# A windowed attention block: positions, slot two's scores and the turned maxima in another order

### Which function is being tuned?

```python
h = layernorm(x, n1_w, n1_b)
win, pad_hw = window_partition(h, 14)                  # 9 windows of 14 x 14 per image, padded
q, k, v = split(win @ qkv_w + qkv_b)                   # 12 heads of 32
attn = einsum('bqc,bkc->bqk', q * 32 ** -0.5, k)
rel_h = einsum('bhwc,hkc->bhwk', r_q, rel_pos_h[coords])
rel_w = einsum('bhwc,wkc->bhwk', r_q, rel_pos_w[coords])
attn = softmax(attn + rel_h[..., None] + rel_w[..., None, :])
out = einsum('bqk,bkc->bqc', attn, v) @ proj_w + proj_b
x = x + window_unpartition(out)
return x + gelu(layernorm(x, n2_w, n2_b) @ lin1_w + lin1_b) @ lin2_w + lin2_b
```

### What does the change do?

TensorE: all five `positions` come right behind slot one's `turn_max`; slot two's scores come after them, one ahead of `k0` and one behind each part of `k0` and of the first two parts of `k1`. Slot two's `turn_max` moves from behind the first two columns of slot one to ahead of them. The three `turn_rel` move from slot two's steps 0 and 1 to slot one's steps 3, 4 and 5. ScalarE: slot two's `max_out` comes ahead of slot one's exponentials. VectorE: `rel_out` of the first bank comes ahead of `divide`, the other two stay behind it. GpSimd: `place_k` for the next group comes ahead of `place_values`. SyncE: slot two's `max_rows` come ahead of `windows_in` and `spread`.

```diff
--- before.py
+++ after.py
@@ -381,29 +381,24 @@
                 qkv(ni, ng, n, "q0", uses, lambda k: scores(i, n, range(1 + k, 2 + k)))
                 qkv(ni, ng, n, "q1", uses, lambda k: scores(i, n, range(4 + k, 5 + k)) if k < 2 else None)
                 turn_max(i, n, uses)
+                for k in (4, 0, 1, 2, 3):
+                    positions(k, n, uses)
                 scores(i, n + 1, range(1))
-                positions(4, n, uses)
-                scores(i, n + 1, range(1, 2))
-                positions(0, n, uses)
-                positions(1, n, uses)
-                scores(i, n + 1, range(2, 3))
-                positions(2, n, uses)
-                positions(3, n, uses)
-                scores(i, n + 1, range(3, 4))
-                qkv(ni, ng, n, "k0", uses, lambda k: scores(i, n + 1, range(4, 5)) if k == 1 else None)
-                qkv(ni, ng, n, "k1", uses, lambda k: scores(i, n + 1, range(5, 6)) if k == 0 else None)
+                qkv(ni, ng, n, "k0", uses, lambda k: scores(i, n + 1, range(1 + k, 2 + k)))
+                qkv(ni, ng, n, "k1", uses, lambda k: scores(i, n + 1, range(4 + k, 5 + k)) if k < 2 else None)
             else:
                 scores(i, n, range(6))
                 turn_max(i, n, uses)
                 scores(i, n + 1, range(6))
+            turn_max(i, n + 1, uses)
 
             for s in range(NU // 2):
                 columns(i, n, 2 * s)
                 columns(i, n, 2 * s + 1)
                 if s > 0:
                     values(i, n, s - 1)
-                else:
-                    turn_max(i, n + 1, uses)
+                if more and s >= 3:
+                    turn_rel(ni, ng, s - 3, n + 1, uses)
 
         def second(i, g, last, uses):
 
@@ -419,9 +414,6 @@
                     values(i, n - 1, NU // 2 - 1)
                 else:
                     values(i, n, s - 1)
-                if more and s < 2:
-                    for k in range(2 * s, min(2 * s + 2, 3)):
-                        turn_rel(ni, ng, k, n, uses)
                 if more and 1 <= s < 3:
                     for k in range(2 * s - 2, min(2 * s, 3)):
                         turn_v(k, n, uses)
@@ -554,10 +546,9 @@
             if more:
                 for name in AFTER_MAX:
                     projected(ni, ng, n, name, uses)
+            max_out(i, n + 1, uses)
             for u in range(NU):
                 exps(i, n, u)
-                if u == 1:
-                    max_out(i, n + 1, uses)
                 if u == 7:
                     values_out(i, n, 0)
             values_out(i, n, 1)
@@ -663,10 +654,10 @@
             dve.scalar_tensor_tensor(dst[:, 1, at], pa[:, use[0]], bias[:, g:g + 1], dst[:, 0, at].bitcast(F32),
                                      ALU.add, ALU.subtract).then_inc(s_pf[use[0]], 1)
 
-        def rel_out(i, g, n, uses):
+        def rel_out(i, g, n, uses, ks=range(3)):
             for z in range(2):
                 wait(dve, s_rel[z], 32 * (3 * i + g))
-            for k in range(3):
+            for k in ks:
                 use = uses(n, f"R{k}")
                 bank = full(use)
                 m, at = (4 * HALF, 4 * HALF, CUT)[k], 4 * HALF * k
@@ -725,10 +716,12 @@
                 q_k_lo(ni, ng, n, "k1", uses)
             if norm:
                 normalise(i + 1)
+            if more:
+                rel_out(ni, ng, n + 1, uses, range(1))
             if g or not first:
                 divide(pi, pg)
             if more:
-                rel_out(ni, ng, n + 1, uses)
+                rel_out(ni, ng, n + 1, uses, range(1, 3))
                 v_tiles(ni, ng, n + 1, uses)
                 if norm:
                     split_h(i + 1, uses)
@@ -825,10 +818,10 @@
                 rest_out(ni, ng, uses(n, "T4"))
             if g == 1 and not last:
                 rstd(i + 1)
-            place_values(i, n)
             if more:
                 k1 = uses(n, "k1")
                 place_k(ni, 2 * ng, ((s_pf[k1[0]], k1[1] + 1),))
+            place_values(i, n)
 
         def image(i, first, last):
             uses = Uses(i, last)
@@ -906,13 +899,13 @@
                 keep(ni, ng, n, uses)
             if g or not first:
                 sums_out(pi, pg)
+            evacuated(uses(n + 1, "M"))
+            max_rows(sp, n + 1)
             if more:
                 sp.wait_ge(s_tw, 64 * (3 * ni + ng + 1))
                 windows_in(sp, ng)
             if g or not first:
                 spread(pi, pg)
-            evacuated(uses(n + 1, "M"))
-            max_rows(sp, n + 1)
             if g or not first:
                 store(pi, pg)
             if more:
```

### What did one profiled run look like?

The page is one execution under the profiler, slowest core; times in us unless marked ns, Lnnn a source line. Parts: engine busy times, 40 slices in busy tenths (PEclk is TensorE's granted clock), DMA queues, the critical chain, the costliest instruction groups (busy, mean ns, idle before and its releaser), DMA issues. The chain is left out here.

```text
span 2367.5 us, 38130 instructions
## 1 busy us (share of the span) xinstructions
PE 2098.4 (89%) x13536; PEld 1766.4 (75%) x13536; DVE 1139.6 (48%) x2348; ACT 723.1 (31%) x1541; POOL 629.0 (27%) x1109
## 2 busy tenths in 40 slices
PE   3789898998898888898898747999999999999999
PEld 2667676776676666676676636999999999999998
DVE  6354453553453543544544316555555555555552
ACT  4234343343343343343433323111111111111111
POOL 1433433334323323324333211111111111111110
PEclk9899899999999999999999868999999999999999
DMA  2655656546556556556565432111111111111000
GB/s 81 129 130 122 138 128 131 136 116 143 120 119 139 117 120 130 134 123 143 119 136 118 112 128 95 41 41 41 40 40 40 40 40 40 40 40 40 27 28 27
DMA packets 141523, 217.19 MB, mean 92 GB/s; under 512 B 70039, under 2 KB 101251, under 8 KB 141352
## 3 DMA queue, kind: packets, MB, share of 16 engines
q1 hardware_dynamic: 103896, 145.28, 22.8%
q0 software_dynamic: 37456, 69.72, 14.9%
HBM read 69.64 MB, written 46.79 MB: 49 GB/s over the span
## 5 line engine op out<-in xcount | busy, mean ns | idle before, releaser
L692 DVE TENSOR_REDUCE Mx<-ps 98x2 f32<-98x392 f32 (+2 forms) x576 | 276.8, 521 | 279.7 <-PE ps L301 252.2
L1153 PE MATMUL pY<-W,Hd 128*128 128x384 f32 x2304 | 408.7, 335 | 0.0
L1153 PEld LDWEIGHTS pY<-W,Hd 128*128 128x128 f32 x2304 | 399.9, 188 | 1.2
L1140 PE MATMUL pH<-h2T,W 128*128 128x512 f32 x1728 | 396.3, 390 | 3.7 <-DVE h2T L1245 3.7
L238 PE MATMUL pa<-hT,Wqkv 128*128 128x512 f32 x1296 | 361.2, 414 | 34.5 <-issue 32.0
L1140 PEld LDWEIGHTS pH<-h2T,W 128*128 128x128 f32 x1728 | 325.0, 188 | 71.2 <-issue 4.1
L339 PE MATMUL pt<-Xs,Ks 128*98 128x196 f32 (+2 forms) x1920 | 251.0, 277 | 63.7 <-DMA Xs<-M 56.2
L238 PEld LDWEIGHTS pa<-hT,Wqkv 128*128 128x128 f32 x1296 | 237.7, 198 | 79.5 <-issue 38.2
L339 PEld LDWEIGHTS pt<-Xs,Ks 128*98 128x98 f32 (+2 forms) x1920 | 215.6, 180 | 107.1 <-DMA Xs<-M 62.1
L1189 ACT ACTIVATE GH<-pH,lb 128x512 f32<-128x512 f32 x192 | 132.5, 690 | 373.7 <-PE pH L1140 366.1
L516 ACT ACTIVATE P<-pt 98x392 f32<-98x392 f32 x384 | 172.4, 495 | 238.4 <-PE pt L339 236.1
(11 more groups left out here) (124 smaller groups left out, 2383.3 us busy)
## 6 DMA issues: line engine op xcount, KB each, us to landing
Ks<-K POOLq DMA_DIRECT2D x96, 256.0 KB, 5.8
Xs<-Q SPq DMA_DIRECT2D x96, 256.0 KB, 4.9
Xs<-RT SPq DMA_DIRECT2D x96, 224.0 KB
positions_windows<-TS SPq DMA_DIRECT2D x96, 165.4 KB
Ks<-K POOLq DMA_DIRECT2D x96, 128.0 KB, 6.6
AOn<-AOraw POOLq DMA_DIRECT2D x96, 128.0 KB, 3.8
R<-sums SPq DMA_DIRECT2D x24, 512.0 KB
heads_out<-AOn SPq DMA_DIRECT2D x24, 512.0 KB, 3.4
```

What stands on the lines that cost most here:

```text
L692: dve.tensor_reduce(dst, src, AX.X, ALU.max).then_inc(s_red, 1)
L1140: mm = pe.matmul(pH[:, m % 2], W1[:, a, k, 128 * m:128 * m + 128], hT[:, b, k], start=(k == 0 and (a, b) == (0, 0)), stop=(k == KB - 1 and ...
L1153: mm = pe.matmul(pY[:, j, 0:DIM], Hd[:, a, m, 128 * j:128 * j + 128], W2[:, b, m], start=(m == 0 and (a, b) == (0, 0)), stop=(m == FB - 1 ...
```

### What were the times without the change?

| | |
|---|---|
| time, median of 3 runs (lowest, highest) | 2351.83 us (2340.58, 2360.69) |
| the profiled execution: its time, span of its trace | 2369.22 us, 2367.5 us |
| granted TensorE clock, mean | 0.949 |
| TensorE matmuls (PE) busy | 2098.4 us (89%) |
| VectorE (DVE) / ScalarE (ACT) / GpSimd (POOL) busy | 48% / 31% / 27% |
| L692, VectorE's maxima: 576, mean of one | 276.8 us, 521 ns |
| stretch 600 to 800 us (stage 1): PE / DVE / ACT busy | 173.65 / 93.46 / 78.42 us |

### What happened to the run time?

New time over old: 0.9932, so faster.

| | before | after |
|---|---|---|
| time, median | 2354.03 us | 2338.57 us |
| lowest, highest (20 runs each) | 2340.58, 2369.19 | 2324.72, 2356.22 |
| span of the trace | 2367.5 us | 2338.1 us |
| granted TensorE clock, mean of the span | 0.949 | 0.963 |
| DVE / ACT / POOL busy | 48% / 31% / 27% | 49% / 31% / 27% |

The ratio is 0.9932, with a 95% interval of 0.9911 to 0.9952: 0.7% or 15.5 us faster. It lies inside the forecast range and on the other side of it than forecast (+16 us). The two traces differ by 29.4 us, more than the medians: the profiled execution of before was one of its long ones (2369.22 us), that of after lies near its median (2339.86 us).

The account below looks back on a forecast made before the run. TensorE's order was taken to set the end, busy almost throughout each of 24 serial groups. Scores 56, late reads 23 and turned v 10, minus maxima 56 and rel's rows 17, gave +16 us: about 2368 us, range 2325 to 2402.

Parts of the forecast that it names:

- the price of the gap: TensorE's wait for the rows of maxima before slot two's columns, counted at 56.2 us in all, 2.3 us a group.
- The wait for the rows of maxima goes, -56 us: Before slot two's columns: maxima turned and issued early land some 3 us before needed, so all 56.2 us goes.
- Rel's rows get more time, -17 us: Before slot two's scores: of 37.9 us waiting, about 17 us goes; part becomes waiting for q1's low part.
- Scores behind the positions are bound by VectorE's maxima, +2.4 us a group: Slot two's scores, now after all positions, end near 764.6 and delay slot one's columns: 56 us in all.
- The reads of positions come late, +23 us: windows_in, behind the maxima's issues, lands near 772.4; rel's turns need it near 771.4: 1 us a group, about 23 us.
- Turned v waits for low parts behind the division, +10 us: Evacuating rel's second and third banks waits behind the division, so turn_v may wait 0.4 us more, 10 us.
- Moving rel's turns is neutral: Moving rel's turns from slot two to slot one neither costs nor gains time: 0 us in the sum.
- The way to the other side: VectorE's maxima and late windows_in hide better, half the loss is unpaid: about 2325 us; chance of faster 0.23.

### Why the prediction missed: the clock behind the gap was not priced

The change made the kernel 0.7% faster (ratio 0.9932, 0.9911 to 0.9952; 15.5 us), and the forecast was 16 us slower, within 1%. The time stayed within 1%, but went down and not up.

**The main cause of the gain** is the clock. Before slot two's columns TensorE stood idle for the rows of maxima, 2.3 us a group and up to 3.9; in the changed kernel it does not, and it keeps its clock: slot two's mean granted clock rose from 0.90 to 0.99. TensorE's busy time in slot two fell from 15.51 to 13.24 us a group. Of this, 0.87 is rel's turns, which moved into slot one (its busy time with and without them is 10.67 and 9.80), so 1.40 us a group, 31 us in the 22 groups compared, are the same matmuls at 2.4 GHz instead of partly at 1.2. With ten matmuls put into the gap of the old kernel, and nothing else changed, slot two's clock rose to 1.00, slot two fell from 16.24 to 14.68 us and the time by 1.2% (ratio 0.9882). The rest of the group nets out in the two traces: the stretch from the first position to slot two's columns was 22.5 us and is 23.3, with rel's 0.87 us in it now, so what the gap gave there the later scores took.

**The step that failed** is the price of the gap: the forecast counted the wait for the maxima at its own length, 56 us, and the matmuls behind it at the same cost before and after. The trace of before could have told: behind a wait of 3.37 us eight matmuls of the columns took 1.65 us, and eight more, 8 us later, 0.97. With 31 us for it, +16 would have been -15, beside -15.5 measured, but that closeness is luck: other terms were off as well, in both directions (below), and the two traces that the 31 us come from differ by 29.4 us.

The terms one by one:

- *The wait for the rows of maxima goes, -56 us.* Right: no such wait is left in the trace.
- *Rel's rows get more time, -17 us, although a part turns into the wait for q1's low part.* Wrong: the whole of it turned. The wait for rel's rows fell from 37.9 to 19.3 us, that of the positions for the low part rose from 6.0 to 32.3, so the two together rose by 7.7 us.
- *Scores behind the positions are bound by VectorE's maxima, +2.4 us a group.* Right in kind and somewhat too large: +1.9 us (9.78 to 11.68). Scores to turned maxima took 7.6 us in one group of the trace, where 8.3 was forecast. From slot one's turned maxima to its columns, this term and the one before it together, the group took 1.52 us more (11.81 to 13.33), 33 us in 22 groups where +39 was forecast.
- *The reads of positions come late, +23 us.* Right in kind, too large: 10.0 us of waiting.
- *Turned v waits for low parts behind the division, +10 us.* Right, +12.9 us: 10.0 to 22.9 us.
- *Moving rel's turns is neutral.* Wrong. Given the rest of the change they must be early: with them back in slot two the turned v waited 67.2 us for low parts and the kernel took 2403 us, ratio 1.0201 to before.
- *The way to the other side:* the forecast named maxima and reads hiding better than counted. They did, by some 12 and 13 us, but the first 12 are less than what the wait for q1's low part took away; the larger share was the clock, which it did not name.

**What the parts are worth.** The new order of positions and scores alone gave more than the whole change (2319.5 us, ratio 0.9854, against 0.9932). Its cost of 1.64 us a group ahead of slot one was not a cost at all: from the first position to slot two's columns takes 22.5 us with the old order and 22.2 with the new, since the rows of maxima come down behind the reads of positions and the spread sums. Later scores only turn idle time into work, the longest wait falls from 3.9 to 1.3 us, and the mean clock of slot two goes from 0.90 to 0.98. This also corrects the forecast's sum in kind: it set +56 and -56 side by side as two effects, while they are largely one, and the early issue was not needed for it. Turning, negating and issuing the maxima early without the rest gave nothing (ratio 1.0038, 1.0007 to 1.0070): the wait moved on to rel's turns (38.8 us), which wait for a VectorE that stands in the division. And in the changed kernel the early issue on SyncE costs time: put back behind the reads and the spread, the ratio to before was 0.9784 (0.9719 to 0.9849) instead of 0.9932. It delays the chain that ends in the turned v: in the changed kernel SyncE issued the reads of positions 15.1 us after the first position, and 11.4 us with its order put back, and the turned v's 22.9 us of waiting are gone.

What stays open: how much the early part of rel ahead of the division and the swap on GpSimd bring each by itself. They were not tried alone. Nor was the changed kernel run with its clock held down, so the 31 us are an estimate from busy times; what is shown by a run is the 1.2% of the old kernel.

### What carries over to other kernels?

Price a wait of TensorE twice, with its length and with what the matmuls behind it cost at the lower clock; compare the duration of one and the same matmul right behind the gap and a few us later. When one of several late transfers on a queue is moved ahead, ask what falls behind it, and follow the chain to its next link: a wait removed from one link came back at the next in three of the kernels here (at rel's turns, at the next group's keys, at the next group's maxima), and the cheap cure was to give TensorE other work while the chain ran. When a wait in a list shrinks, look for the line that took its place, as the positions' wait for q1's low part did here. Time the distance between two points that a transfer sets (22.5 us here) before counting work put between them as a cost.

### What did the runs show of the hardware?

TensorE's granted clock fell to half, 1.2 of 2.4 GHz, for a part of slot two in 19 of the first 22 groups of the kernel before, behind waits of 1.8 to 3.9 us; in the other three, behind no wait and waits of 1.1 and 2.1 us, it stayed at 2.4 GHz. In the kernel with the maxima early alone it fell behind a wait of 2.03 us that another of 0.65 us followed. With the positions' order alone, where the waits ahead of slot two are at most 1.3 us, it stayed up in 19 of 22 groups; the mean of slot two was 0.89 in the other three, behind waits of 0.9, 1.2 and 1.3 us, while one of 1.1 us passed. In the changed kernel it fell in two groups, behind waits of the turned v of 2.0 and 2.8 us, and not in one with 2.2 us. So the length of the one wait did not decide it alone. Ten matmuls that compute nothing of use bought 1.2%.

The Trainium skill, "TensorE: Matmul & The Clock Gate", Part 1 on the HAM clock gate, says that "the default state is throttled, and activity releases the throttle"; the filled gap agrees on the activity, with slot two's clock at 1.00 instead of 0.90. The same part puts the penalty of the ramp at the start of a kernel below 1% of a typical kernel's span. This kernel meets slow matmuls again in most of its groups, and ending those ahead of slot two was worth 1.2% of its time (ratio 0.9882).
